# Larger transfers and a doubled output tile in a transformer decoder layer

## The chip, the cores and the metric

The kernel runs on one core of one Trainium2 chip. The metric is the device time of one execution in microseconds (us).

## The reference

One decoder layer: causal self-attention, cross-attention to a context of 77 rows, and a feed-forward part, each behind a layer norm and with a residual, for a batch of 2, 1024 positions, 256 channels and 16 heads of 16. The scores are divided by `DH ** -0.5`, that is multiplied by 4.

```python
def _mha(xn, kv_src, Wq, bq, Wk, bk, Wv, bv, causal):
    q = jnp.einsum('btc,hcd->bhtd', xn, Wq) + bq[None, :, None, :]
    k = jnp.einsum('bsc,hcd->bhsd', kv_src, Wk) + bk[None, :, None, :]
    v = jnp.einsum('bsc,hcd->bhsd', kv_src, Wv) + bv[None, :, None, :]
    scores = jnp.einsum('bhtd,bhsd->bhts', q, k) / DH ** (-0.5)
    ...
    attn = jax.nn.softmax(scores, axis=-1)
    out = jnp.einsum('bhts,bhsd->bhtd', attn, v)
    return out.transpose(0, 2, 1, 3).reshape(b_, t_, h_ * d_)
xn1 = _ln(x, g1, be1)
x = x + (_mha(xn1, xn1, ..., causal=True) @ W1 + b1)
xn2 = _ln(x, g2, be2)
x = x + (_mha(xn2, encoder_out, ..., causal=False) @ W2 + b2)
xn3 = _ln(x, g3, be3)
return x + jax.nn.relu(xn3 @ Wf1 + bf1) @ Wf2 + bf2
```

## The kernel before

Work comes in stages: layer norm and the projections of q, k and v; the causal attention; the projection by W1, a layer norm and the projection of the cross queries; the cross attention; the feed-forward part.

An attention runs over 8 groups of 4 heads. `q`, `k` and the cross `q` are written to HBM in three bf16 parts (`q_dram`, `k_dram`, `qc_dram`) and read back as stacks: 96 rows, six blocks of 16 channels, block `i` of part `QP[i]` for the queries and `KP[i]` for the keys, so that one bf16 matmul over 96 rows gives the product of the sums. Block loads are `load_blocks`, one transfer of 128 KB for each block of a group; `load_stacks` calls it. There are 3 buffers of stacks in the causal attention (Q and K, 12 transfers for each group) and 5 in the cross attention (Q alone, 6; the keys are loaded once). Three more rows of a stack (`ROWS` to `ROWS_S`) hold the shift, which is minus the row maximum in three bf16 parts.

For each group TensorE first makes all scores in chunks into three banks (L966, with the mask at L970), VectorE reduces them to row maxima (L1194), GpSimd splits the maxima into three parts (`split_shift`), TensorE transposes them (L977), VectorE copies them to `shift_t` (L1207), and SP writes them into the stack (`load_shift`, 3 transfers, L461). Then TensorE makes the scores again from 99 rows with keys on the partitions (`score`, L1003), ScalarE takes the exponential (L779), GpSimd masks the diagonal blocks (L652), and TensorE multiplies by the values (`product`, L1028) into `out_region`. `v_group` holds 16 value columns and 16 columns of ones for each head, so 16 of 32 output rows are heads and the others are row sums.

ScalarE copies `out_region` to `out_t` (`copy_out`, L787) once the transfers out of `out_t` for all groups before have landed. SP takes the row sums (`pack_sums`, L394) and the heads (`pack_heads`, 4 transfers, L402) out of it. For each pair of groups VectorE inverts the sums (`invert_sums`, L1222), SP stores the inverses to HBM (`store_recips`, L469), reads them back spread over 128 partitions (`spread_recips`, L479), and VectorE multiplies the heads by them (`divide_heads`, L1231).

The order of all this is one list, `a.pe`, that every engine walks in its own way: the maxima run 1.35 groups ahead of the scores (2.3 in the cross attention), and `moves` and `load_at` say at which unit of scores SP and VectorE do their steps. In the causal attention a group has 8 units in step 0, sums and heads of the group before are packed at unit 8, inverted and stored after unit 15, divided after unit 31; stack `g + 2` is loaded from the start of group `g`, when the scores of group `g - 1` are done. A wait on an engine holds whatever stands behind it in its list.

Of the kernel before, what the change touches and what calls it, by code (L numbers as in the profile page):

```python
# [26 lines left out]
P = 128  # L27
# [17 lines left out]
ROWS = D * len(QP)  # L45
ROWS_S = ROWS + PARTS
# [16 lines left out]
class Attention:  # L63
# [8 lines left out]
    def __init__(self, causal, keys, buffers, lead, gap, rows):  # L72
# [16 lines left out]

        self.chunks = []  # L90
# [15 lines left out]
        self.load_at = list(range(2 * len(QP))) if causal else list(range(len(QP)))  # L106
        self.order(lead, gap, rows)

    def order(self, lead, gap, rows):
# [27 lines left out]
        for g in range(NG):  # L137
            for u, (ui, h, k) in enumerate(self.units):
                while stream and stream[0][0] <= g + unit_at[u] + lead:
                    use(stream.pop(0)[1])  # L140
                self.pe.append(("score", g, u))
                if u + 1 == len(self.units) or self.units[u + 1][0] != ui:
                    if ui:
                        self.pe.append(("product", g, ui - 1))
                    elif g:
                        self.pe.append(("product", g - 1, self.n_steps - 1))
        for _, what in stream:
            use(what)
        self.pe.append(("product", NG - 1, self.n_steps - 1))
        self.use_at = {what: i for i, what in enumerate(self.uses)}  # L150

# [4 lines left out]
    def unit_index(self, g, ui):  # L156

        return g * len(self.units) + sum(u[0] < ui for u in self.units)
# [14 lines left out]

    def masks(self, g, ui):

        return self.kt * g + sum(len(pieces) for pieces, _ in self.steps[:ui + 1])
# [23 lines left out]
def build(nc, x, w_qkv, w_ctx, w_mid, w_f1, w_f2, ctx_t, cols, rows, out):  # L200
# [10 lines left out]
    with ExitStack() as ctx:  # L211
# [37 lines left out]
        v_group = sb("v_group", [P, 3, TILES, GH, 32])  # L249
        out_t = sb("out_t", [P, T])  # L250
# [79 lines left out]
        class Sems:  # L330
            def __init__(self, pre, a):
# [12 lines left out]
                self.sums_in, self.heads_in = s("sums_in"), s("heads_in")  # L344
# [44 lines left out]
        def pack_sums(eng, s, g):  # L389

            eng.wait_ge(s.out_copied, g + 1)
# [5 lines left out]
        def pack_heads(eng, s, g):  # L397

            eng.wait_ge(s.out_copied, g + 1)
# [9 lines left out]
        def _(sp):  # L409
# [33 lines left out]
            def load_stacks(a, s, g, blks=range(2 * len(QP))):  # L443
                par = g % a.nb

                at_least(sp, s.scores, len(a.units) * (g - a.nb + 1))
                q_blks = [b for b in blks if b < len(QP)]
                load_blocks(q_dram if a.causal else qc_dram, q_stack[:, par, :, :], QP, slice(g, g + 1), s.q_in[par],
                            blks=q_blks)
                if a.causal:  # L450
                    load_blocks(k_dram, k_self[:, par, :, :], KP, slice(g, g + 1), s.q_in[par],
                                blks=[b - len(QP) for b in blks if b >= len(QP)])

            def attention(a, s, lo, hi=None):

                def load_shift(g):
                    sp.wait_ge(s.max_read, a.use_at["shift", g] + 1)
                    for k in range(PARTS):
                        n = GH * TILES
                        dst = q_stack[ROWS + k:ROWS + k + 1, g % a.nb, :, :]  # L460
                        sp.dma_start(dst.rearrange("o h (i t) -> o (h i) t", t=P), shift_t[k * n:(k + 1) * n, :])\  # L461
                            .then_inc(s.shift_in[g % a.nb], 16)
# [19 lines left out]
                for op, *what in a.pe[lo:hi]:  # L482
                    if op == "m" and a.uses[what[0]][0] == "shift":
                        load_shift(a.uses[what[0]][1])
                    if op == "score" and a.behind("packed", *what) is not None:
                        pack_sums(sp, s, a.behind("packed", *what))
                        pack_heads(sp, s, a.behind("packed", *what))
# [9 lines left out]
                    if op == "score" and what[0] and what[1] in a.load_at:  # L497
# [3 lines left out]
                        if a.causal and what[0] == NG - 2 and blk < len(KP):  # L501
# [4 lines left out]
                if hi is None:  # L506
                    if not a.causal:
                        pack_sums(sp, s, NG - 2)
                        pack_heads(sp, s, NG - 2)
                    pack_heads(sp, s, NG - 1)  # L510
# [43 lines left out]
        def _(pool):  # L554
# [60 lines left out]
            def attention(a, s, lo=0, hi=None):  # L615
                def set_v(g):
# [4 lines left out]
                    if a.causal:  # L621
                        at_least(pool, s.pv, a.n_steps * (g - 2))
                        src = v_self[:, g, :, :].rearrange("p i (h d) -> p i h d", d=D)
                        dst = v_group[:, g % 3, :, :, 0:D]
                    else:
                        src = v_ctx[:, :, :].rearrange("p g (h d) -> p g h d", d=D)
                        dst = v_group[0:S_CTX, 0, :, :, 0:D]
# [45 lines left out]
            made(pool.memset(v_group[:, :, :, :, D:32], 1.0))  # L673
# [37 lines left out]
            pool.wait_ge(S2.pv, CROSS.n_steps * NG)  # L711
# [10 lines left out]
        def _(act):  # L722
# [48 lines left out]
            def attention(a, s):  # L771
                def exp(g, u):
                    ui, h, k = a.units[u]
                    unit, width = len(a.units) * g + u, a.unit_width(u)
                    if u == 0 or a.units[u - 1][0] != ui:

                        at_least(act, s.pv, a.n_steps * g + ui - P_SLOTS + 1)
# [5 lines left out]
                def copy_out(g):  # L783
                    act.wait_ge(s.pv, a.n_steps * (g + 1))
                    at_least(act, s.sums_in, 16 * g)
                    at_least(act, s.heads_in, 16 * GH * g)
                    nc.scalar.activation(out_t[:, :], out_region, ACT.Copy).then_inc(s.out_copied, 1)  # L787

                for op, *what in a.pe:
# [4 lines left out]
                    if op == "score" and a.step_end(*what) == 0 and what[0]:  # L794
                        copy_out(what[0] - 1)
                if not a.causal:
                    copy_norm(2 * NCH)
                copy_out(NG - 1)
                pack_sums(act, s, NG - 1)
# [61 lines left out]
        def _(pe):  # L861
# [87 lines left out]
            def attention(a, s, lo, hi=None):  # L949
# [4 lines left out]
                def chunk(use, g, c):  # L954

                    t, h0, nh, s0, w = a.chunks[c]
                    if c == 0 and g == 0 and a.causal:
                        pe.wait_ge(half_in, 16 * len(QP) * 2)
                    elif c == (a.late_chunk if g == 0 else 0):
                        pe.wait_ge(s.q_in[g % a.nb], 16 * len(QP) * (1 + a.causal) * (g // a.nb + 1))  # L960
# [31 lines left out]
                def score(g, u):  # L992
# [3 lines left out]
                    if u == 0:  # L996
                        pe.wait_ge(s.shift_in[g % a.nb], 16 * PARTS * (g // a.nb + 1))
# [11 lines left out]
                def product(g, ui):  # L1009

                    if a.causal:
                        pe.wait_ge(s.masked, a.masks(g, ui))
# [6 lines left out]
                    for i, q0, w, off in a.steps[ui][0]:  # L1019
                        for bank in range(2):  # L1020
                            lo, hi = max(q0, BANK * bank), BANK * (bank + 1)
                            if lo >= hi:
                                continue
                            last = i == a.kt - 1 or a.causal and bank == 0 and i == 3
                            for h in range(GH):
                                v = v_group[0:a.kp, g % 3, i, h, :] if a.causal else v_group[0:a.kp, 0, g, h, :]
                                o = off + lo - q0
                                ins = nc.tensor.matmul(out_region[32 * h:32 * h + 32, lo:hi], v,  # L1028
                                                       probs[0:a.kp, slot, h, o:o + hi - lo],
                                                       start=(i == 0), stop=last, skip_group_check=True)  # L1030
# [48 lines left out]
            pe.wait_ge(S1.out_copied, NG)  # L1079
# [18 lines left out]
            def feed_out(n):  # L1098
                pe.wait_ge(hid_low, (FF // P) * (n + 1))
                if n == 0:  # L1100
                    pe.wait_ge(wf2_halves, 2)
                    pe.wait_ge(S2.out_copied, NG)
# [28 lines left out]
        def _(dve):  # L1131
# [53 lines left out]
            def attention(a, s, lo, hi=None):  # L1185
# [16 lines left out]
                def shift_rows(use, g):  # L1202
                    if g:

                        dve.wait_ge(s.shift_in[(g - 1) % a.nb], 16 * PARTS * ((g - 1) // a.nb + 1))
# [162 lines left out]
```

## Time and profile before

| | us |
|---|---|
| median of 2 runs | 601.63 (600.74 to 602.53) |
| the profiled execution's own time | 604.44 |
| its span in the profile | 602.7 |
| TensorE busy, share of the span | 84% |
| VectorE, ScalarE, GpSimd busy | 55%, 53%, 31% |
| mean granted TensorE clock | 0.904 |
| DMA bytes | 48.13 MB in 41547 packets |

Times within the profile count from the start of the span. Engines: PE is TensorE, PEld its weight loads, DVE VectorE, ACT ScalarE, POOL GpSimd, SP the engine that issues nearly all transfers; SPq and ACTq are their issues. L12 is line 12 of the kernel. Shares are means over stages with different limits, so the rows further down are read by stage.

### The profile page before, as it was taken

Reading aid. Unit: us, or ns where it says so; the run is one execution under the profiler, and the core shown is the slowest. Engines: PE = TensorE matmul, PEld = TensorE weight load, DVE = VectorE, ACT = ScalarE, POOL = GpSimd, SP = SyncE. Lnnn points to the kernel's source line nnn. Section 1 sums busy time; section 2 is a strip of 40 time slices with the busy share of each in tenths; the row PEclk is TensorE's granted clock in tenths of the full one; section 3 lists DMA queues with packets and bytes.
Section 4 is the critical chain, followed back from the end, with each engine's and each line's share of the span. In section 5 each row is a group of like instructions: output and inputs, shape, how many; then the busy total and the mean of one; then the engine's idle time right before and its main releaser. Section 6 shows DMA issues by size and latency. Waiting matters only on the chain.

```text
span 602.7 us, 8878 instructions
## 1 busy us (share of the span) xinstructions
PE 505.8 (84%) x3296; PEld 293.5 (49%) x3296; DVE 332.2 (55%) x645; ACT 317.8 (53%) x614; POOL 186.3 (31%) x288
## 2 busy tenths in 40 slices
PE   1598875999989999999989778639779858999887
PEld 1385642444434443344334344424333547988877
DVE  3166985877876887687733035635341447263440
ACT  3685312776855676577666631336454645354460
POOL 2497950222221222123222531313214254030200
PEclk9999996999997999799999987855675869999999
DMA  8145954043544344346305146873833320101001
GB/s 283 50 145 171 208 142 88 1 73 54 82 81 66 61 73 91 52 73 33 59 4 159 21 141 104 145 138 58 128 63 75 69 58 1 36 1 36 19 17 36
DMA packets 41547, 48.13 MB, mean 80 GB/s; under 512 B 13728, under 2 KB 29856, under 8 KB 41504
## 3 DMA queue, kind: packets, MB, share of 16 engines
q1 hardware_dynamic: 41368, 47.53, 38.3%
q8 instruction: 26, 0.43, 0.4%
q14 instruction: 17, 0.14, 0.1%
q10 hardware_dynamic: 136, 0.03, 0.0%
HBM read 30.66 MB, written 12.03 MB: 71 GB/s over the span
## 4 chain that ended last, share of the span: by engine, by line
PE 59%; DVE 10%; DMA 10%; ACT 7%; SPq 5%; issue 3%; POOL 3%; ACTq 0%; DVEq 0%
PE ps L1028 12%; PE ps L914 11%; PE ps L1003 10%; PE ps L966 9%; PE ps L1115 8%; DVE max_a L1194 5%; PE ps L898 4%; DMA stacks<-shift_t 4%; ACT arena_p L779 3%; DMA recips<-recip_rows 2%; SPq L430 2%; PE ps L988 2%; DVE max_b L1194 2%; PE ps L970 2%; DMA recip_rows<-sums 1%
## 5 line engine op out<-in xcount | busy, mean ns | idle before, releaser
L779 ACT ACTIVATE arena_p<-ps 128x512 f32<-128x512 f32 (+4 forms) x416 | 190.4, 551 | 112.0 <-PE ps L1003 110.1
L1194 DVE TENSOR_REDUCE max_a<-ps 128x1 f32<-128x512 f32 (+4 forms) x280 | 160.0, 621 | 56.9 <-PE ps L966 39.4
L1003 PE MATMUL ps<-stacks 99*128 99x512 bf16 (+2 forms) x448 | 150.9, 371 | 27.7 <-DMA stacks<-shift_t 19.3
L966 PE MATMUL ps<-stacks 96*128 96x77 bf16 (+4 forms) x640 | 143.4, 299 | 15.7 <-DVE max_a L1194 11.6
L966 PEld LDWEIGHTS ps<-stacks 96*128 96x128 bf16 x640 | 58.4, 110 | 82.0 <-DVE max_a L1194 39.8
L1028 PE MATMUL ps<-arena_p,v_group 128*32 128x512 f32 (+4 forms) x896 | 96.8, 553 | 0.5 <-POOL arena_p L652 0.5
L652 POOL TENSOR_SCALAR_AFFINE_SELECT arena_p<-arena_p 128x512 f32<-128x512 f32 x64 | 39.9, 635 | 170.7 <-ACT arena_p L779 170.7
L1003 PEld LDWEIGHTS ps<-stacks 99*128 99x128 bf16 (+1 forms) x448 | 45.8, 108 | 91.7 <-ACT arena_p L779 40.4
L1194 DVE TENSOR_REDUCE max_b<-ps 128x1 f32<-128x384 f32 (+3 forms) x88 | 52.5, 636 | 18.1 <-PE ps L970 18.1
L1174 DVE TENSOR_TENSOR xs<-ps,xs 128x512 f32<-128x512 f32 x24 | 16.4, 689 | 64.0 <-PE ps L914 43.6
L914 PE MATMUL ps<-wf2r,hid_r 128*128 128x256 f32 x384 | 47.2, 284 | 4.9 <-DVE hid_r L1307 3.8
L970 PE MATMUL ps<-maskb,identb 128*128 128x128 bf16 x256 | 50.9, 225 | 0.0
L597 POOL TENSOR_TENSOR xs<-xs,row 128x256 f32<-128x256 f32 x48 | 39.2, 851 | 33.3 <-DVE xn L1149 33.3
L914 PEld LDWEIGHTS ps<-wf2r,hid_r 128*128 128x128 f32 x384 | 46.4, 192 | 6.0 <-DVE hid_r L1307 4.5
L848 ACT ACTIVATE hid_r<-ps,col 128x512 fp32r<-128x512 f32 x32 | 22.0, 688 | 51.3 <-PE ps L1115 48.7
L1115 PE MATMUL ps<-xn_r,wf_high 128*128 128x512 f32 x128 | 41.8, 409 | 6.7 <-DVE xn_r L1300 6.7
L1028 PEld LDWEIGHTS ps<-arena_p,v_group 128*32 128x32 f32 (+1 forms) x896 | 24.3, 115 | 36.8 <-issue 30.9
L1307 DVE TENSOR_TENSOR hid_r<-arena_p,hid_r 128x512 fp32r<-128x512 f32 x32 | 27.9, 875 | 23.7 <-ACT arena_p L851 23.6
L868 PE MATMUL ps<-identf,xn 128*128 128x128 f32 x96 | 17.7, 340 | 26.0 <-ACT xn L808 11.6
L606 POOL TENSOR_TENSOR parts<-arena_p,parts 128x512 bf16<-128x512 f32 (+1 forms) x26 | 29.1, 1148 | 26.5 <-ACT parts L760 26.4
L1157 DVE SCALAR_TENSOR_TENSOR arena_p<-ps,col,parts 128x512 f32<-128x512 f32 (+1 forms) x26 | 18.5, 721 | 31.7 <-ACT parts L753 31.7
L753 ACT ACTIVATE parts<-ps,col 128x512 bf16<-128x512 f32 (+1 forms) x26 | 17.0, 662 | 28.8 <-PE ps L898 28.6
(70 smaller groups left out, 516.8 us busy)
## 6 DMA issues: line engine op xcount, KB each, us to landing
stacks<-qc_parts SPq DMA_DIRECT2D x48, 128.0 KB, 4.5
stacks<-q_parts SPq DMA_DIRECT2D x42, 128.0 KB, 4.5
stacks<-k_parts SPq DMA_DIRECT2D x42, 128.0 KB, 5.2
arena_h<-out_t SPq DMA_DIRECT2D x64, 64.0 KB, 2.4
recips<-recip_rows SPq DMA_DIRECT2D x8, 512.0 KB
q_parts<-parts SPq DMA_DIRECT2D x8, 384.0 KB, 2.6
k_parts<-parts SPq DMA_DIRECT2D x8, 384.0 KB, 2.8
qc_parts<-parts SPq DMA_DIRECT2D x8, 384.0 KB, 2.7
```

The source lines that it names most:

```text
L597: ins = pool.tensor_tensor(xt, xt, row[:, r, :], ALU.add)
L606: pool.tensor_tensor(p[:, 2, :], rest[:, u % 4, 0:width], p[:, 1, :], ALU.subtract)\
L652: pool.affine_select(out=blk, in_=blk, compare_op=ALU.is_ge, fill=0.0, base=0, pattern=[[0, GH], [1, P]], channel_multiplier=-1).then_inc( ...
L779: nc.scalar.activation(probs[0:a.kp, a.probs_slot(g, ui), h, k * BANK:k * BANK + width], ps[0:a.kp, unit % S_BANKS, 0:width], ACT.Exp, sca ...
L914: ins = nc.tensor.matmul(acc[:, j, :], lhs_t(k, j), rhs(k), start=(k == 0), stop=(k == n_k - 1))
L966: ins = nc.tensor.matmul(m_bank(use)[:, o:o + w], q_stack[0:ROWS, g % a.nb, h, t * P:(t + 1) * P], k_rows(ROWS, g, h, s0, s0 + w), start=T ...
L970: ins = nc.tensor.matmul(m_bank(use)[:, o + w - P:o + w], identb[:, :], maskb[:, :], start=False, stop=True)
L1003: ins = nc.tensor.matmul(ps[0:keys, unit % S_BANKS, lo - k * BANK:hi - k * BANK], k_rows(ROWS_S, g, h, i * P, i * P + keys), q_stack[:, g ...
L1028: ins = nc.tensor.matmul(out_region[32 * h:32 * h + 32, lo:hi], v, probs[0:a.kp, slot, h, o:o + hi - lo], start=(i == 0), stop=last, skip_ ...
L1115: ins = nc.tensor.matmul(ps[:, 2 + u % 4, :], wf1r[hw][:, kc, f * P:(f + 1) * P], xn_r[:, hx, k % 2, kc, :], start=(i == 0), stop=(i == le ...
L1194: nc.vector.tensor_reduce(dst, m_bank(use)[:, 0:nh * w].rearrange("p (h w) -> p h w", h=nh), AX.X, ALU.max).then_inc(s.max_read, 1)
L1307: nc.vector.tensor_tensor(hid_r[:, LO, f, :], full[:, (U_H + u) % 2, :], hid_r[:, HI, f, :], ALU.subtract).then_inc(hid_low, 1)
```

## The change

- Stacks: blocks of the same part, or of consecutive parts, are loaded together. The queries' blocks come as runs of 3, 2 and 1 (`Q_RUNS`), each from one part read several times by a zero-stride dimension; the keys' as runs of parts 0 to 2, 0 to 1 and 0 (`K_RUNS`). To make a stack's row one piece of 8 KB in HBM, the channels of a group are permuted on the host (`by_channel`) to channel-major order. A causal stack takes 6 transfers for 12, a cross stack 3 for 6. `load_at` spreads them over units 0 to 5 (cross: 0, 2, 4). Group 0 of the causal attention is still loaded in halves, block by block.
- Shift rows: 1 transfer for 3.
- Heads: ones and values alternate in `v_group`, so that the heads of a group are every second partition of `out_t`: 1 transfer for 4.
- `out_t` has two halves, and `copy_out` waits for the transfers of group `g - 2`; `v_group` has 2 buffers for 3, and `set_v` waits for the products of group `g - 2` where it waited for those of `g - 3`.
- `pieces`, `product_at` and `n_copies` say the same order as before in another form.

```diff
+Q_RUNS = [(0, 0, 3), (3, 1, 2), (5, 2, 1)]
+K_RUNS = [(0, 0, 3), (3, 0, 2), (5, 0, 1)]
...
-        self.load_at = list(range(2 * len(QP))) if causal else list(range(len(QP)))
+        self.load_at = list(range(2 * len(Q_RUNS))) if causal else list(range(0, 2 * len(Q_RUNS), 2))
...
-        v_group = sb("v_group", [P, 3, TILES, GH, 32])
-        out_t = sb("out_t", [P, T])
+        v_group = sb("v_group", [P, 2, TILES, GH, 32])
+        out_t = sb("out_t", [P, 2, T])
...
             eng.dma_start(sums[r0:r0 + GW, :],
-                          out_t[D::2 * D, :].rearrange("h (s c) -> h s c", c=sums.shape[1])).then_inc(s.sums_in, 16)
+                          out_t[1::2 * D, g % 2, :].rearrange("h (s c) -> h s c", c=sums.shape[1]))\
+                .then_inc(s.sums_in[g % 2], 16)
...
-            for h in range(GH):
-                eng.dma_start(heads_out[r0 + h * D:r0 + (h + 1) * D, g // 2, :],
-                              out_t[2 * D * h:2 * D * h + D, :]).then_inc(s.heads_in, 16)
+            eng.dma_start(heads_out[r0:r0 + GW, g // 2, :],
+                          out_t[0::2, g % 2, :])\
+                .then_inc(s.heads_in[g % 2], 16)
...
-                                 src[which[blk], gs, :, lo:hi].rearrange("g (h d) t -> d (g h) t", d=D))\
+                                 src[which[blk], gs, :, lo:hi].rearrange("g (d h) t -> d g h t", d=D))\
...
+            def load_run(src, dst, g, arrived, blk, part, n, same):
+
+                rows_of = src[part:part + (1 if same else n), g, :, :].rearrange("p (d h) t -> p d (h t)", d=D)
+                sp.dma_start(dst[blk * D:(blk + n) * D, :, :].rearrange("p h t -> p (h t)"),
+                             rows_of.to_broadcast([n, D, GH * T]) if same else rows_of).then_inc(arrived, 16)
+
-            def load_stacks(a, s, g, blks=range(2 * len(QP))):
+            def load_stacks(a, s, g, runs=range(2 * len(Q_RUNS))):
...
+                for n in runs:
+                    if n < len(Q_RUNS):
+                        load_run(q_dram if a.causal else qc_dram, q_stack[0:ROWS, par, :, :], g, s.q_in[par],
+                                 *Q_RUNS[n], True)
+                    elif a.causal:
+                        load_run(k_dram, k_self[0:ROWS, par, :, :], g, s.q_in[par], *K_RUNS[n - len(Q_RUNS)], False)
...
-                    for k in range(PARTS):
-                        n = GH * TILES
-                        dst = q_stack[ROWS + k:ROWS + k + 1, g % a.nb, :, :]
-                        sp.dma_start(dst.rearrange("o h (i t) -> o (h i) t", t=P), shift_t[k * n:(k + 1) * n, :])\
-                            .then_inc(s.shift_in[g % a.nb], 16)
+                    sp.dma_start(q_stack[ROWS:ROWS_S, g % a.nb, :, :].rearrange("k h (i t) -> k (h i) t", t=P),
+                                 shift_t[:, :]).then_inc(s.shift_in[g % a.nb], 16)
...
-                        at_least(pool, s.pv, a.n_steps * (g - 2))
-                        dst = v_group[:, g % 3, :, :, 0:D]
+                        at_least(pool, s.pv, a.n_pieces * (g - 1))
+                        dst = v_group[:, g % 2, :, :, 0::2]
...
-                    at_least(act, s.sums_in, 16 * g)
-                    at_least(act, s.heads_in, 16 * GH * g)
+                    if n == 0:
+                        at_least(act, s.sums_in[g % 2], 16 * (g // 2))
+                        at_least(act, s.heads_in[g % 2], 16 * (g // 2))
...
+    def by_channel(a):
+
+        return a.reshape(-1, NG // B, GH, D).transpose(0, 1, 3, 2).reshape(a.shape[0], H * D)
```

## Rows read from the trace of the kernel before

**Rows 1.** Stages: length, PE, PEld, DVE, ACT, POOL busy, PEclk, DMA share, GB/s.
```profile
155.40:189.10 33.70, 30.97 (x230) 13.37 (x233) 24.66 (x43) 20.46 (x47) 6.70 (x14) 0.90 0.42 73
189.10:217.10 28.00, 27.94 (x229) 12.31 (x228) 22.51 (x41) 20.04 (x46) 6.69 (x14) 1.00 0.39 68
217.10:250.40 33.30, 31.01 (x229) 13.29 (x231) 24.58 (x43) 20.38 (x46) 6.69 (x14) 0.90 0.42 74
```
**Rows 2.** TensorE in time: start, length, engine, line, operation [idle before, releaser].
```profile
99.24 0.61 PE L1003 MATMUL ps<-stacks 99*128 99x512 bf16 x1 [5.59 <-DMA stacks<-shift_t]
...
173.98 0.22 PE L966 MATMUL ps<-stacks 96*128 96x128 bf16 x1
...
180.93 0.50 PE L966 MATMUL ps<-stacks 96*128 96x384 bf16 x1 [2.67 <-DVE max_a L1194]
```
**Rows 3.** SP's issues in time order, causal group 2.
```profile
155.45 2.65 SPq L430 DMA_DIRECT2D stacks<-q_parts  x6
...
162.74 0.61 SPq L394 DMA_DIRECT2D sums<-out_t  x1
...
166.56 1.99 SPq L430 DMA_DIRECT2D stacks<-k_parts  x4
168.60 0.42 SPq L469 DMA_DIRECT2D recip_rows<-sums  x1
```
**Rows 4.** SP's issues and TensorE in time order, cross attention.
```profile
360.51 6.63 SPq L430 DMA_DIRECT2D stacks<-qc_parts  x12
...
380.42 5.83 SPq L430 DMA_DIRECT2D stacks<-qc_parts  x12
...
378.34 3.02 PE L966 MATMUL ps<-stacks 96*128 96x77 bf16 x32 [1.50 <-DVE max_a L1194]
...
395.92 0.65 PE L1003 MATMUL ps<-stacks 99*77 99x512 bf16 x1 [4.46 <-DMA stacks<-shift_t]
...
406.79 0.65 PE L1003 MATMUL ps<-stacks 99*77 99x512 bf16 x1 [5.03 <-DMA stacks<-shift_t]
```
**Rows 5.** DMA view of 172.5 to 179.2, one recips transfer: GB/s in 40 slices, packets.
```profile
GB/s 0 0 0 0 0 0 0 0 98 171 122 98 147 196 147 171 147 98 147 122 122 147 122 122 122 122 122 122 147 122 25 73 98 0 0 0 0 0 0 0
DMA packets 136, 0.52 MB, mean 78 GB/s; under 512 B 8, under 2 KB 8, under 8 KB 136
```
**Rows 6.** The page's DMA queues: ACT's queue, with its two sums transfers.
```profile
q10 hardware_dynamic: 136, 0.03, 0.0%
```
**Rows 7.** DMA views of 150.7 to 154 and 454.9 to 461.9: us to landing.
```profile
stacks<-shift_t SPq DMA_DIRECT2D x3, 8.0 KB, 1.8
...
stacks<-shift_t SPq DMA_DIRECT2D x3, 8.0 KB, 5.6
```
**Rows 8.** DMA view of 478.2 to 479.4: packets by size, and issues.
```profile
DMA packets 39, 0.16 MB, mean 133 GB/s; under 512 B 0, under 2 KB 0, under 8 KB 39
...
sums<-out_t SPq DMA_DIRECT2D x1, 16.0 KB
```
**Rows 9.** DMA view of 318.9 to 334: GB/s while the feed-forward weights load.
```profile
GB/s 65 130 130 65 130 43 195 369 456 391 477 380 364 380 391 385 363 347 350 347 231 0 0 0 0 0 0 0 0 0 0 0 0 0 0 0 0 0 0 0
```
**Rows 10.** SP's issues in time order, ahead of the causal attention.
```profile
63.44 3.26 SPq L430 DMA_DIRECT2D stacks<-q_parts  x6
...
77.30 0.38 SPq L426 DMA_DIRECT2D q_parts<-parts  x1
...
86.34 2.83 SPq L430 DMA_DIRECT2D stacks<-q_parts  x6
```
**Rows 11.** ScalarE, VectorE and GpSimd in time.
```profile
81.43 0.39 ACT L753 ACTIVATE parts<-ps,col 128x154 bf16<-128x154 f32 x1 [6.89 <-PE ps L898]
...
166.57 0.54 DVE L1222 RECIPROCAL sums<-sums 128x64 f32<-128x64 f32 x1
...
134.42 0.61 POOL L628 COPY v_group<-arena_v 128x512 f32<-128x512 f32 x1
```
**Rows 12.** ScalarE's waits: us in total, times, longest.
```profile
ACT out_t L787 <- DMA arena_h<-out_t: 15.9, 4, 5.9
```

More of the change, by code:

```diff
@@ L141, in order, with first_unit, pieces_to @@
                 self.pe.append(("score", g, u))
[L142 to L146, printed above, removed]
+                for lag, n in self.product_at.get(u, []):
+                    if g >= lag:
+                        self.pe.append(("product", g - lag, n))
         for _, what in stream:
             use(what)
-        self.pe.append(("product", NG - 1, self.n_steps - 1))
+        self.pe.append(("product", NG - 1, self.n_pieces - 1))
         self.use_at = {what: i for i, what in enumerate(self.uses)}
+    def first_unit(self, ui):
+        return sum(u[0] < ui for u in self.units)
+    def pieces_to(self, step):
+        g, ui = divmod(step, self.n_steps)
+        return self.n_pieces * g + sum(p[0] <= ui for p in self.pieces)
     def unit_width(self, u):
@@ L156, in unit_index @@
     def unit_index(self, g, ui):
-        return g * len(self.units) + sum(u[0] < ui for u in self.units)
+        return g * len(self.units) + self.first_unit(ui)
     def behind(self, what, g, u):
@@ L500, in attention @@
                             load_stacks(a, s, what[0] - 1 + a.nb, [blk])
-                        if a.causal and what[0] == NG - 2 and blk < len(KP):
+                        if a.causal and what[0] == NG - 2:
                             sp.wait_ge(S1.scores, len(a.units) * (NG - 2))
@@ L671, in attention @@
                             set_v(what[0] + 1)
-            made(pool.memset(v_group[:, :, :, :, D:32], 1.0))
+            made(pool.memset(v_group[:, :, :, :, 1::2], 1.0))
             def low_half(k):
@@ L794, in attention @@
                     if op == "score" and a.step_end(*what) == 0 and what[0]:
-                        copy_out(what[0] - 1)
+                        copy_out(what[0] - 1, 0)
                 if not a.causal:
                     copy_norm(2 * NCH)
-                copy_out(NG - 1)
-                pack_sums(act, s, NG - 1)
+                for n in range(a.n_copies):
+                    copy_out(NG - 1, n)
+                pack_sums(act, a, s, NG - 1)
             def apply_norm(k):
@@ L1007, in score, with product @@
                     ins.then_inc(s.scores, 1)
-                def product(g, ui):
+                def product(g, n):
+                    ui, parts_of = a.pieces[n]
+                    tiles = a.steps[ui][0]
                     if a.causal:
-                        pe.wait_ge(s.masked, a.masks(g, ui))
+                        pe.wait_ge(s.masked, a.kt * g + tiles[-1][0] + 1)
                     else:
@@ L1018, in product @@
                     slot = a.probs_slot(g, ui)
[L1019 to L1030, printed above, removed]
+                    for m, bank in parts_of:
+                        i, q0, w, off = tiles[m]
+                        lo, hi = max(q0, BANK * bank), BANK * (bank + 1)
+                        last = i == a.kt - 1 or a.causal and bank == 0 and i == 3
+                        for h in range(GH):
+                            v = v_group[0:a.kp, g % 2, i, h, :] if a.causal else v_group[0:a.kp, 0, g, h, :]
+                            o = off + lo - q0
+                            ins = nc.tensor.matmul(out_region[32 * h:32 * h + 32, lo:hi], v,
+                                                   probs[0:a.kp, slot, h, o:o + hi - lo],
+                                                   start=(i == 0), stop=last, skip_group_check=True)
                     ins.then_inc(s.pv, 1)
@@ L1078, in _ @@
             turn_norm(NCH + 1)
-            pe.wait_ge(S1.out_copied, NG)
+            pe.wait_ge(S1.out_copied, SELF.n_copies * NG)
             qc(0)
```

86 lines of the change are left out of this document (49 added, 37 removed).

## The prediction

> **What bounds the kernel now.** I read the busy time by stage first. In the causal attention TensorE is busy in nearly every microsecond of an ordinary group: 27.94 of 28.00 us at full clock. Groups 2 and 4 take 33.7 and 33.3 us; the row of group 2 shows clock 0.90 and nearly 3 idle us [rows 1]. So two groups lose 5.7 and 5.3 us, 11.0 together, and the rest of this part is bound by TensorE. TensorE's own list shows where: 5.59 us idle ahead of the first score, for the shift rows, and 2.67 us in group 2, for a maximum on VectorE [rows 2]. VectorE was then held by the reciprocals, which come last in a chain of transfers that SP issues one by one [rows 3]. In the cross attention TensorE waits about 5 us for shift rows in each of its first two groups [rows 4]. So what counts is when a transfer lands: the stacks before the first maximum of their group, the shift rows before the group's first score, the row sums before the reciprocal.
>
> **How many DMA engines a transfer gets.** One recips transfer is 0.52 MB in 136 packets, of which 8 are under 512 B: 128 rows of 4 KB and 8 closing packets [rows 5]. Its source is [8 rows, 16 copies, 1024], its destination 128 partitions. ACT's queue ran two sums transfers, source [4, 16, 64], destination 64 partitions, of 64 packets of 256 B each: 136 packets in all are 2 x (64 + 4) [rows 6]. So a transfer whose one side leads with 8 closes on 8 engines, and one that leads with 4 on 4. Read on: the leading dimension of the narrower side sets the engines. The new stack runs lead with 3, 2 and 1: the first source is [3, 16, 4096] for 48 partitions, the second [2, 16, 4096] for 32, the third has 16 rows. I count 3, 2 and 16 engines, where each 128 KB block now leads with 16 on both sides. The shift rows, [3, 32, 128], get 3. Heads lead with 64 and keep 16; the sums keep 4.
>
> The Trainium skill says so too, in "DMA: Bandwidth & Descriptors", section "Rules for kernel authors": a leading zero-stride broadcast of c copies confines the whole DMA to at most c engines. It speaks against this change; the 8 closing packets agree, and by it the sum below stays as it is.
>
> Transfers in one engine's queue wait for each other. Shift rows land in 1.8 us alone, but in 5.6 us when issued behind a recips transfer [rows 7]. And the narrow ones use the same engines: a sums transfer issued at the start of a 1.2 us window, while recips moves, shows not one packet under 512 B in it, only 39 packets of recips and heads [rows 8], although recips leaves eight engines free. So I put the 3, 2 and 4 engines on the same few.
>
> The same page, section "Why a DMA increments its semaphore by 16 and not by 1", has the lowest-numbered engines carry such a transfer; no row names an engine. By it the sum stays; were the engines to go round, it would be the second rival's.
>
> **The price of a stack.** A run on 3 engines is 384 KB, one on 2 is 256 KB: 128 KB per engine in both. Upper price: recips moves 0.52 MB in 25 of 40 slices of 6.7 us, 4.2 us, on 8 engines: 15.6 GB/s each, so 8.4 us per 128 KB [rows 5]. Lower price: the feed-forward weights move at 350 to 390 GB/s on 16 engines, up to 24 GB/s each, so 5.5 us [rows 9]. I take 8.4 for the first run, a broadcast like recips that starts while all its engines are busy, and 5.5 for the others, nearer the weights' plain rows. On the busiest engine a causal stack (Q and K) is 8.4 + 3 x 5.5 + 0.8 for the two wide runs = 25.7 us (bounds 22.8 and 34.4), a cross stack (Q alone) 8.4 + 5.5 + 0.4 = 14.3 (11.4 to 17.2). Start and landing add the 1.8 us of a lone shift transfer.
>
> **Part by part, causal.** *Start.* Stack 1 is issued at 63.44 [rows 10] and holds its engines until 63.44 + 27.5 = 90.9. The store at 77.30 queues behind it, and ScalarE's 81.43 step needs that buffer back [rows 10, 11]: 9.5 us late, with the context projection, the maxima and the issue of stack 2 (86.34) behind it. The first shift rows then queue behind stack 2: 86.34 + 9.5 + 27.5 + 0.5 for their own 32 packets per engine = 123.9, where TensorE now starts at 99.24 [rows 2]. Plus 25 (19 to 42).
>
> *Groups 1, 3, 5.* Loads start at a group's start; the first maximum that needs them comes 173.98 - 155.45 = 18.5 us later (shown in group 2) [rows 2, 3]. The stack lands after 27.5: 9.0 us of stall each, 27 together (6.1 to 17.7 each).
>
> *Groups 2, 4.* SP issues the sums at 162.74, behind the loads [rows 3]. They now land near 155.45 + 27.5 = 183.0, and VectorE stands at the reciprocal from 166.57 [rows 11], with every later maximum queued behind it; TensorE runs on for about 1.5 us, until its three banks are full. 14.9 us each, 30 together (12.0 to 23.6 each). The stack has landed by then and adds nothing. In group 6 no stack is loaded.
>
> *Clock.* Group 2's 2.67 us of idleness made it 5.7 us longer, so a stall costs some 3 us more at the reduced clock; five stalls, 15. What leaves: the 11.0 us of groups 2 and 4, since after the sums the queue is empty, the loads of K no longer stand between sums and store (1.99 us of issue) and the store (168.60) no longer queues behind them [rows 3]. Together 27 + 30 + 15 - 11 = 61 (46 to 104).
>
> **Cross.** Stacks 0 and 1 are issued at 360.51. The first maximum of group 1, 20 of 32 matmuls into the row at 378.34, is at 380.2 [rows 4]. Stack 0 lands at 376.6, in time; stack 1 needs 11.4 more (no fresh start) and lands at 388.0: 7.8 late. Stacks 2 and 3, issued from 380.42, follow in the same queue until 388.0 + 22.8 = 410.8, and the shift rows of group 0 behind them: first score near 411.5 for 395.92. Stack 4 waits for stores that queue there as well: 411 + 1.8 + 14.3 = 427, shift rows behind it 427.5 for 406.79, so 20.7 late [rows 4]. Stacks 5 to 7 alternate with shift rows at 14 us a stack against groups of some 9, partly covered by five buffers. I take 22 (12 to 48).
>
> **The rest.** Doubling out_t: ScalarE waits 15.9 us in 4 stops for the heads [rows 12]. Inside the cross attention shift rows come later anyway; one mean stop, 4.0, leaves the way into the feed-forward: minus 4 (0 to minus 6). set_v waits for one more group of products. Nothing: TensorE issues that last product right behind the scores of step 0, and the mask just ahead of the copy at 134.42 [rows 11] already waits for their exponentials; without that cover the masks queued on GpSimd, and the products behind them, would move by the difference. The strided write of v_group, even at double its 0.61 us, lies in GpSimd's idle time. SP issues 6 runs for 12 blocks, 1 for 4 heads, 1 for 3 shift rows: it waits more, and frees nothing that ends last.
>
> **Sum.** 25 + 61 + 22 - 4 = 104, bounds 71 and 194. The profiled execution took 604.44 us, so 708; from the median, 601.63, it is 706 (673 to 796). A measurement of this kernel tells about 2% from no change.
>
> **Rivals.** *Spread over all 16 engines as now* (chance 0.10): a stack needs no more than today's, the 11.0 us go, 4 go with out_t, SP's shorter issue (six fewer at 0.44, as 2.65 for six [rows 3], ahead of a shift row) gives about 2 at the start, and half of the 10 us that TensorE idles for shift rows in cross groups 0 and 1 goes, with as much again at the reduced clock: 27 less, 575, faster. Place: the queue ahead of shift rows and sums; it decides if a stack lands within 18.5 us of its issue. For it: less issue time, four times longer packets. Against it: 8 and 4 closing packets.
>
> The Trainium skill, same page and section "Rules for kernel authors", says to coalesce many small transfers, since under 64 KB one pays mostly overhead; by that this rival would hold. No row shows it for these sizes.
>
> *Narrow, but each run on other engines* (0.06): the runs go side by side, the longest takes 8.4 + 1.8 plus some 2.7 of issue = 13, inside 18.5; only the 11.0 go: 590, within 2%. Against it the sums row of [rows 8].
>
> *All narrow runs at the pace of recips* is the upper bound, 796, part of the forecast.
>
> **How the numbers follow.** The forecast holds 0.80, the rivals 0.10 and 0.06, and 0.04 is for gains and losses mixed to near zero or for times above 796. Low end 640: under the lower bound, since several waits may overlap more than I add; high end 790. Below lies 0.16, above some 0.03. Faster 0.12, same 0.04, slower 0.84.
>
> **What would show it.** Right: closing packets of 3, 2 and 16 for a stack; long stretches of loads at some 30 to 70 GB/s; shift rows and sums with 10 us and more to landing; VectorE waiting for sums in groups 2 and 4, TensorE for stacks in 1, 3 and 5; first score near 124. Wrong: loads at 130 GB/s with 16 closing packets each, and ordinary 28 us groups.

## The result, and the profile after

The changed kernel takes 725.58 us (median of 11 runs, 719.04 to 732.07) beside 602.41 for the kernel before: ratio 1.204, 95% interval 1.199 to 1.209. The profiled execution has a span of 724.0 us for 602.7, so 121.3 us more.

The chain that ended last (shares of the span by what it waited for or worked on), and the count of DMA packets, both from the page of the kernel after:

```profile
PE 41%; DMA 36%; ACT 7%; DVE 7%; POOL 5%; issue 2%; SPq 0%; ACTq 0%; DVEq 0%
...
DMA packets 29768, 48.11 MB, mean 66 GB/s; under 512 B 7518, under 2 KB 24414, under 8 KB 27614
```

The same bytes as before moved in fewer and larger packets (29768 for 41547), and DMA, 10% of the chain on the page of before, is now 36%. TensorE in time order, after (start, length, operation, idle before it and what ended that):

```profile
127.40 0.61 PE L1034 MATMUL ps<-stacks 99*128 99x512 bf16 x1 [19.57 <-DMA stacks<-shift_t]
...
183.00 0.27 PE L997 MATMUL ps<-stacks 96*128 96x128 bf16 x1 [9.62 <-DMA stacks<-k_parts]
...
224.04 0.61 PE L997 MATMUL ps<-stacks 96*128 96x512 bf16 x1 [14.81 <-DVE max_b L1225]
271.04 0.27 PE L997 MATMUL ps<-stacks 96*128 96x128 bf16 x1 [10.11 <-DMA stacks<-k_parts]
310.69 0.61 PE L997 MATMUL ps<-stacks 96*128 96x512 bf16 x1 [14.68 <-DVE max_b L1225]
355.88 0.27 PE L997 MATMUL ps<-stacks 96*128 96x128 bf16 x1 [8.91 <-DMA stacks<-k_parts]
...
498.51 0.65 PE L1034 MATMUL ps<-stacks 99*77 99x512 bf16 x1 [9.56 <-DMA stacks<-shift_t]
517.25 0.65 PE L1034 MATMUL ps<-stacks 99*77 99x512 bf16 x1 [13.21 <-DMA stacks<-shift_t]
...
544.08 0.42 PE L997 MATMUL ps<-stacks 96*128 96x77 bf16 x4 [4.77 <-DMA stacks<-qc_parts]
564.76 0.65 PE L1034 MATMUL ps<-stacks 99*77 99x512 bf16 x1 [2.94 <-DMA stacks<-shift_t]
595.83 1.97 PE L896 MATMUL ps<-identf,xn 128*128 128x128 f32 x8 [1.48 <-ACT arena_p L802]
608.41 1.19 PE L1146 MATMUL ps<-xn_r,wf_high 128*128 128x512 f32 x2 [7.04 <-DVE xn_r L1333]
```

The first row answers to 99.24 in [rows 2]; the rows at 498.51 and 517.25 to those at 395.92 and 406.79 in [rows 4]. Odd groups wait for the stack itself, even groups for VectorE, and VectorE's list says for what (the first of the two answers to 166.57 in [rows 11], which had no wait):

```profile
223.01 0.55 DVE L1254 RECIPROCAL sums<-sums 128x64 f32<-128x64 f32 x1 [16.31 <-DMA sums<-out_t]
...
309.67 0.55 DVE L1254 RECIPROCAL sums<-sums 128x64 f32<-128x64 f32 x1 [16.17 <-DMA sums<-out_t]
```

SP issues those sums behind the stack from 195.49, and VectorE gets them 20.2 us after the issue:

```profile
202.79 0.60 SPq L411 DMA_DIRECT2D sums<-out_t  x1
```

Groups 1 and 2 by stage (columns as in [rows 1], whose first row is group 2):

```profile
154.68:195.49 40.81, 31.13 (x229) 13.46 (x233) 22.79 (x41) 20.47 (x46) 6.78 (x14) 0.83 0.17 47
195.49:242.23 46.74, 31.18 (x229) 13.08 (x233) 24.42 (x43) 20.60 (x46) 6.74 (x14) 0.82 0.18 53
```

Group 1 took 28.3 us before (clock 1.00, DMA share 0.42); it is 12.5 longer, 9.6 of it the stall and 2.9 more busy time at clock 0.83. The stack that is late there, by slices of 0.74 us from its issue (first row: tenths of the 16 DMA engines that are busy):

```profile
DMA  0022615413122993011121211111111111010000
GB/s 0 0 33 100 178 22 145 112 33 100 45 59 69 262 72 34 11 78 78 67 100 67 89 78 61 78 45 56 56 45 67 45 45 67 38 57 22 22 17 0
```

After the heads' burst (262) the load trickles, mostly at 45 to 100 GB/s, until 28 us after its issue, and one tenth of the engines is busy, at times two; 3 of 16 would be 0.19. The same delay shows at the start, in ScalarE's step that stood at 81.43 in [rows 11]:

```profile
93.47 0.39 ACT L774 ACTIVATE parts<-ps,col 128x154 bf16<-128x154 f32 x1 [17.39 <-DMA q_parts<-parts]
```

### The profile page after: what moved, and what is told of

It is laid out like the page before. It is cut to its first block, busy times and chain, and to the rows that moved or that the text cites. A ratio compares the mean times of both kernels' runs of the same rounds, so it can differ in the third digit from the quotient of the medians.

```text
span 724.0 us, 8738 instructions
## 1 busy us (share of the span) xinstructions
PE 518.0 (72%) x3296; PEld 299.3 (41%) x3296; DVE 333.2 (46%) x645; ACT 319.7 (44%) x614; POOL 186.3 (26%) x288
## 2 busy tenths in 40 slices
DMA packets 29768, 48.11 MB, mean 66 GB/s; under 512 B 7518, under 2 KB 24414, under 8 KB 27614
## 4 chain that ended last, share of the span: by engine, by line
PE 41%; DMA 36%; ACT 7%; DVE 7%; POOL 5%; issue 2%; SPq 0%; ACTq 0%; DVEq 0%
DMA stacks<-k_parts 10%; DMA stacks<-shift_t 9%; PE ps L942 8%; PE ps L1059 8%; DMA stacks<-qc_parts 7%; DMA sums<-out_t 6%; PE ps L1146 6%; PE ps L1034 6%; PE ps L997 6%; ACT arena_p L802 3%; DVE max_a L1225 3%; PE ps L926 3%; DMA q_parts<-parts 2%; PE ps L1019 2%; POOL stacks L718 1%
## 5 line engine op out<-in xcount | busy, mean ns | idle before, releaser
L997 PE MATMUL ps<-stacks 96*128 96x77 bf16 (+4 forms) x640 | 147.6, 309 | 87.1 <-DVE max_b L1225 30.0
L997 PEld LDWEIGHTS ps<-stacks 96*128 96x128 bf16 x640 | 60.3, 115 | 155.1 <-issue 69.1
L1059 PE MATMUL ps<-arena_p,v_group 128*32 128x512 f32 (+4 forms) x896 | 102.5, 581 | 0.5 <-POOL arena_p L673 0.5
L1001 PE MATMUL ps<-maskb,identb 128*128 128x128 bf16 x256 | 53.2, 233 | 0.0
L1254 DVE RECIPROCAL sums<-sums 128x64 f32<-128x64 f32 x8 | 4.4, 550 | 64.3 <-DMA sums<-out_t 64.3
```

Of the source, the lines that this page charges most:

```text
L997: ins = nc.tensor.matmul(m_bank(use)[:, o:o + w], q_stack[0:ROWS, g % a.nb, h, t * P:(t + 1) * P], k_rows(ROWS, g, h, s0, s0 + w), start=T ...
L1001: ins = nc.tensor.matmul(m_bank(use)[:, o + w - P:o + w], identb[:, :], maskb[:, :], start=False, stop=True)
```

## The experiments

Each ran beside the kernel before on the same chip; ratios are to that. Line numbers differ by a few between kernels.

**1. All runs back to blocks of 16 rows.**

```diff
-Q_RUNS = [(0, 0, 3), (3, 1, 2), (5, 2, 1)]
-K_RUNS = [(0, 0, 3), (3, 0, 2), (5, 0, 1)]
+Q_RUNS = [(i, p, 1) for i, p in enumerate(QP)]
+K_RUNS = [(i, p, 1) for i, p in enumerate(KP)]
```

> The changed kernel, but each stack comes in blocks of 16 rows of 8 KB again (12 transfers for Q and K, 6 for Q alone, each led by 16) in place of the runs led by 3 and 2; the doubled output tile, the single heads and shift transfers, the interleaved V and the new layout stay. Theory (a run is carried by as many DMA engines as it leads with): the six waits of TensorE and VectorE for stacks and row sums in the causal groups go, the first score comes near 99 again in place of 127, the cross attention ends as early as before, and what the rest of the change is worth is left over: about 585 us (570 to 600). Rival (the cost sits in the rest of the change: 8 KB rows, the shift rows in one narrow transfer, the heads read over every second partition): the waits stay where they are, 700 us or more.

593.8 us, ratio 0.983 (0.974 to 0.993). The first score is at 100.70, no row of the causal groups waits for a stack, so the loss sits in the runs and not, as the rival had it, in the rest. Its packets:

```profile
DMA packets 31418, 48.12 MB, mean 81 GB/s; under 512 B 9168, under 2 KB 26064, under 8 KB 29264
```

This counts the engines, if a transfer closes with one packet on each engine that carries it, as the prediction read [rows 5, 6]; no row names an engine. The transfers of the two kernels differ only in 22 sets of runs (Q in 7 causal and 8 cross stacks, K in 7). Six blocks close with 6 x 16 = 96 packets; runs that lead with 3, 2 and 16 close with 21. The difference, 75 x 22 = 1650, is exactly 9168 - 7518.

**2. Only Q in blocks**, K narrow (the first line of that diff alone).

> The changed kernel with only the Q runs undone (six blocks led by 16 each); K still comes in runs led by 3, 2 and 1. Theory (engines by the leading dimension, and transfers that share the few engines add up): the cross attention loads Q alone, so its 30 us go in full; a causal stack lands some 20 us after its issue in place of 28, so TensorE's stalls of 9 to 10 us in groups 1, 3 and 5 fall to about 2, VectorE's waits of 16 for the sums to about 8, and the first score comes some 16 us earlier: about 640 us (615 to 665). Rival (the broadcast of Q is cheap and K is what is slow, or the engines take the two sets of runs side by side): the causal part keeps its stalls within 2 us, and only the cross attention moves or nothing does: 690 to 725.

653.16 us, 1.083 (1.072 to 1.094). TensorE:

```profile
113.92 0.61 PE L1034 MATMUL ps<-stacks 99*128 99x512 bf16 x1 [12.50 <-DMA stacks<-shift_t]
...
200.55 0.61 PE L997 MATMUL ps<-stacks 96*128 96x512 bf16 x1 [9.31 <-DVE max_b L1225]
241.48 0.26 PE L997 MATMUL ps<-stacks 96*128 96x128 bf16 x1 [5.02 <-DMA stacks<-k_parts]
```

The first score comes 13.5 us earlier, odd stalls halve (5.0 where I expected 2), the reciprocal waits 10.8 (I expected 8), and from its second first score to its end the cross attention takes 65.7 us, where the changed kernel needs 78.6. Each of the two alone costs less than both, so K's narrow runs and Q's stand in each other's way: on the same engines, or one behind the other in SP's queue.

**3. The same K runs, led by 48, 32 and 16.** K's parts are stored group by group, so that part and row have one stride:

```diff
-    k_dram = nc.dram_tensor("k_parts", (PARTS, NG, GW, T), BF16).ap()
+    k_dram = nc.dram_tensor("k_parts", (NG, PARTS, GW, T), BF16).ap()
...
+                        sp.dma_start(k_self[blk * D:(blk + nr) * D, par, :, :].rearrange("p h t -> p (h t)"),
+                                     k_dram[g, part:part + nr].rearrange("p (d h) t -> (p d) (h t)", d=D))\
```

> The changed kernel with K's parts stored group by group, so that the same three K runs (the same rows, bytes and count) lead with 48, 32 and 16 in place of 3, 2 and 1; the stores of K's parts become two transfers of 64 partitions each, eight more in all, in the projection. Q stays in runs led by 3, 2 and 1. Theory (engines by the leading dimension): K's runs close with 16 packets each and take about as long as in the kernel before, the stack lands some 20 us after its issue, the odd groups' stalls fall to about 2, the waits for sums to about 8, the start gains some 16 and the cross attention keeps its 30: about 668 us (645 to 690). Rival (size and number of the transfers or the 8 KB rows make the time, whatever dimension leads): within 1% of the changed kernel, 718 to 733.

682.51 us, 1.131 (1.123 to 1.140).

```profile
DMA packets 30085, 48.11 MB, mean 71 GB/s; under 512 B 7835, under 2 KB 24731, under 8 KB 27931
```
```profile
116.33 0.61 PE L1041 MATMUL ps<-stacks 99*128 99x512 bf16 x1 [13.20 <-DMA stacks<-shift_t]
...
239.13 0.26 PE L1004 MATMUL ps<-stacks 96*128 96x128 bf16 x1 [3.68 <-DMA stacks<-k_parts]
```

Rows, bytes and number of K's loads are those of the changed kernel. The leading dimension differs, and with it the place of K's parts in HBM and eight more stores; 43 us go. Closing packets: 7 x (48 - 21) + 8 stores x 16 = 317, and 7835 - 7518 = 317. For Q no run tells the leading 3 from the repeated reading of one part. But K repeats nothing and Q reads no second part; what both have in common is the small leading dimension.

**4. Q in blocks and K led by 48, 32, 16** (2 and 3 together).

> Q in six blocks of 16 rows as in the kernel with every run undone, K in three runs that lead with 48, 32 and 16 (K's parts stored group by group, eight more stores): all other parts of the change stay. If the leading dimension alone made the loss, wide K runs are as good as six K blocks, and three fewer issues per stack cost nothing: 594 us, within 1% of the kernel with all stacks in blocks (588 to 600). Rival (a run of 48 rows of 8 KB is slow for its length as well: K in wide runs kept odd-group stalls of 3 us that K in narrow runs had at 5): the causal groups keep stalls and the time stays over 606.

593.29 us, 0.988 (0.981 to 0.994): no stall for a stack is left in the causal groups. With 2, 3 and the changed kernel this is a square (narrow: led by 3, 2 and 16; wide: by 16 or more): both wide 593, K narrow 653, Q narrow 683, both narrow 726. K costs 60, Q 89, both together 132, somewhat less than the sum. Beside experiment 1, which has K in blocks, the causal part is 3.0 us shorter (235.1 for 238.1), and the first score, behind the eight more stores, comes 2.6 later (103.33 for 100.70).

**5. The row sums from ScalarE's queue.**

```diff
+                        if not a.causal:
+                            pack_sums(sp, a, s, a.behind("packed", *what))
...
                         copy_out(what[0] - 1, 0)
+                        if a.causal:
+                            pack_sums(act, a, s, what[0] - 1)
```

> The changed kernel with the causal row sums issued from ScalarE's own queue, right behind the copy they read, in place of SP's; stacks as changed. Theory A (the sums wait first in, first out behind the stack's runs in SP's queue, while another queue of the same engines is served in turn): the sums land 2 to 4 us after their issue, VectorE's waits of 16 us for them go, and the stalls in groups 2 and 4 fall from 15 to the 9 or 10 that the stack itself costs in the odd groups: some 10 us less, about 714 us (708 to 720). Theory B (the few engines are simply busy until the stack is in, whatever queue asks): the sums land as late as now, no change, 722 to 729.

720.0 us, 1.193 (1.183 to 1.204), an interval that overlaps the changed kernel's. The trace tells more:

```profile
199.37 0.55 ACTq L411 DMA_DIRECT2D sums<-out_t  x1
...
210.51 0.55 DVE L1257 RECIPROCAL sums<-sums 128x64 f32<-128x64 f32 x1 [6.91 <-DMA sums<-out_t]
...
227.44 1.23 DVE L1267 TENSOR_TENSOR arena_h<-arena_h,recips 128x1024 f32<-128x1024 f32 x1 [5.04 <-DMA recips<-recip_rows]
```

The wait falls from 16.3 to 6.9, and the sums come 11.1 us after their issue for 20.2: most of the wait was the order within SP's queue. From a queue of their own they should have come in 2 to 4 by theory A, so the rest is put down to the busy engines, and both theories hold in part. The first part agrees with the Trainium skill, "DMA: Bandwidth & Descriptors", section "Queues, rings and completion order", by which an engine takes turns between the queues that have work for it. But the next link, the spread of the reciprocals, is now late, VectorE waits 5.0 for it, and TensorE behind VectorE. TensorE's waits for ScalarE's exponentials also grow, from 3.2 to 8.7 us. From first score to the end of the causal part only 2.1 us are gained (304.4 to 302.3); 3.4 lie in the start, which the edit doesn't touch.

**6. The rest undone, narrow runs kept**: shift rows in three transfers, heads in four, one output tile. The layout in HBM and V's interleaved columns in two buffers stay.

> The complement of the first experiment: the narrow runs stay (with the layout they need and V's interleaved columns in two buffers), while shift rows in three transfers, heads in four and the single output tile come back. Theory (the runs alone lose the time, the other parts together win some 9 us): 602 + 123 + 9 = 734 us (725 to 745). Rival (the single shift transfer, on the same few engines as the runs, has a share in the loss): 715 us or less.

729.13 us, 1.208 (1.198 to 1.219). Without those three parts the loss is that of the whole change.

**7. What is left over.** Four kernels take apart the small gain of experiment 1. First the blocks with three shift transfers:

```diff
+                    for k in range(PARTS):
+                        n = GH * TILES
+                        dst = q_stack[ROWS + k:ROWS + k + 1, g % a.nb, :, :]
+                        sp.dma_start(dst.rearrange("o h (i t) -> o (h i) t", t=P), shift_t[k * n:(k + 1) * n, :])\
```

> All stacks in blocks of 16 rows again, and the shift rows also undone: three transfers of one row each in place of one that leads with 3. Theory (the shift transfer, 3 engines and 24 KB, is too small to matter by itself; it was late for what was queued ahead of it): TensorE's waits for shift rows at the first score, 6.7 us, and in the cross attention, 3.3 and 6.2, stay within 1 us, 594 us (590 to 597). Rival (the narrow shift transfer costs its own 1 to 2 us in front of every group that waits for it, three waits in all, and some at the reduced clock): 588 us or less.

601.51 us, 0.9995 (0.995 to 1.004). Neither theory foresaw this: without the single shift transfer nothing of the gain remains. Then the blocks with one output tile (`out_t[..., 0, :]` throughout, and `copy_out` waits for group g - 1):

> All stacks in blocks of 16 rows again, and one output tile in place of two: ScalarE's copy waits again until sums and heads of the group before are out. Theory of the prediction (the second tile is worth one mean stop ahead of the feed-forward, 4 us): 598 us (596 to 600). Rival 1 (the way into the feed-forward is set by the row sums, the reciprocals and the spread of them, not by ScalarE's stop, as the tail of the changed kernel suggests): within 1.5 us of 594. Rival 2 (the 9 us that are left over against the kernel before are all the second tile's): 603.

598.64 us, 0.996 (0.991 to 1.001). This is the theory's figure, but it was reckoned from 594, and experiment 1 run again (below) gives 597.5. And, from the other side, the kernel before with the single shift transfer alone (that diff turned round), then with the doubled output tile as well:

> The kernel before with one edit: the shift rows in one transfer that leads with 3, in place of three. Theory (two issues fewer on SP's queue ahead of each group's first score are what the blocks version had over its twin with three shift transfers): the stretch from the context layer norm to the end of the cross attention gets 4 to 7 us shorter, 597 us (594 to 600). Rival (it pays only together with the new layout, whose stack blocks take less of the queue): 602 within 1.5 us.

597.47 us, 0.988 (0.980 to 0.996).

> The kernel before with two edits: the single shift transfer, and the output tile doubled (V in two buffers to make room); old layout, old stack blocks, heads in four transfers. Theory (these two are all that is good in the change): 593.5 us (591 to 597). Rival (the rows of 8 KB are a part of the gain): 598 or more.

597.03 us, 0.990 (0.986 to 0.994). Last, experiment 1 again:

> The first experiment (all stacks in blocks of 16 rows, the rest of the change kept) once more beside the kernel before, in more rounds and on the same chip as the single edits: 593.5 us, ratio 0.983 to 0.987. If it comes out above 0.99, the gain of the rest of the change is not settled by the first run.

597.47 us, 0.990 (0.982 to 0.998): a gain, but 1% and not 1.7%. One edit of the whole change, the single shift transfer, gives as much alone as everything but the runs. SP's issues of the shift rows, kernel of experiment 1 and its twin with three transfers (ns minimum, median, maximum):

```profile
L482 SPq DMA_DIRECT2D stacks<-shift_t x16: 727/783/892, 92.3 to 444.2; - x16
```
```profile
L485 SPq DMA_DIRECT2D stacks<-shift_t x48: 502/590/1154, 93.5 to 453.9; - x48
```

0.78 us in place of 3 x 0.59 = 1.77: one microsecond of SP's time less, 16 times. Alone in the queue, the shift rows of causal group 2 are also through sooner, in the same two kernels (slices of 0.1 us; the issue is at 0.03 and 0.07 us of the window):

```profile
GB/s 0 0 0 0 0 0 0 0 0 0 0 0 0 0 23 51 56 54 54 8 0 0 0 0 0 0 0 0 0 0 0 0 0 0 0 0 0 0 0 0
```
```profile
GB/s 0 0 0 0 0 0 0 0 0 0 0 0 8 57 18 0 0 0 0 46 36 0 0 0 0 33 44 5 0 0 0 0 0 0 0 0 0 0 0 0
```

That this is the cause of the 1% is argued from these rows, not shown. The intervals don't separate the second output tile from nothing.

**8. A mended version**: experiment 4 with three shift transfers and the sums from ScalarE's queue.

> The mended version: Q in blocks of 16 rows, K in runs that lead with 48, 32 and 16, shift rows in three transfers, and the causal row sums issued from ScalarE's queue; doubled output tile, single heads transfer and layout stay. The gains should add only where each wait was the last: against the blocks alone the sums leave some 2 to 3 us in groups 2 and 4 and the shift rows 0 to 2: about 590 us (584 to 596), faster than the kernel before by 2%. Rival (the sums issue on ScalarE, 0.55 us each, holds the exponentials, and the extra stores of K delay the start): 597 or more.

609.77 us, 1.016 (1.010 to 1.023), slower than before. ScalarE in group 2, in this kernel and in that of experiment 4:

```profile
166.42 1.08 ACT L824 ACTIVATE out_t<-ps 128x1024 f32<-128x1024 f32 x1
167.53 0.55 ACTq L414 DMA_DIRECT2D sums<-out_t  x1
168.18 3.60 ACT L813 ACTIVATE arena_p<-ps 128x512 f32<-128x512 f32 x8 [0.68 <-PE ps L1047]
```
```profile
164.94 1.08 ACT L820 ACTIVATE out_t<-ps 128x1024 f32<-128x1024 f32 x1
165.87 3.72 ACT L809 ACTIVATE arena_p<-ps 128x512 f32<-128x512 f32 x8
```

VectorE at the reciprocal of that group, again in this kernel and in that of experiment 4:

```profile
175.72 0.55 DVE L1267 RECIPROCAL sums<-sums 128x64 f32<-128x64 f32 x1 [3.96 <-DMA sums<-out_t]
```
```profile
171.43 0.55 DVE L1261 RECIPROCAL sums<-sums 128x64 f32<-128x64 f32 x1 [1.46 <-DMA sums<-out_t]
```

From first score to the end the causal part takes 247.8 us for 235.1. TensorE idles 8.1 us more in it (19.0 for 10.9) and is busy 4.5 longer for the same work. The rival named a part of the loss: TensorE's waits for ScalarE's exponentials grow from 3.3 to 8.7 us, behind 0.55 us of issue per group. And the sums saved nothing here: with wide stacks in SP's queue they come 8.2 us after an issue from ScalarE's queue and 5.4 after one from SP's, and TensorE's waits for VectorE's maxima grow from 2.2 to 5.7. No run has the sums from ScalarE's queue as its one edit on wide stacks; the three shift transfers alone left the causal part of experiment 7 at 238.8 us, for 238.1 in experiment 1.

## Why the prediction held, and where it did not

*The mechanism* held: 706 was predicted, 725.6 came, within 640 to 790. The closing packets come out exactly as the leading dimension has them (experiments 1 and 3). The Trainium skill, "DMA: Bandwidth & Descriptors", section "Rules for kernel authors", has an outermost dimension under 16 confine the engines, and the count agrees.

*That the narrow transfers share their engines* had a weak support: the view of [rows 8] ends 1.2 us after the issue of the sums, too early to tell. Even the lone transfers of experiment 7 show their first packet 1.1 to 1.4 us after the issue, and in the kernel before small packets are there when the view goes on for 0.8 us more (478.2 to 480.2):

```profile
DMA packets 95, 0.24 MB, mean 121 GB/s; under 512 B 38, under 2 KB 38, under 8 KB 95
```

So the row decided nothing, for the forecast or against the second rival. What speaks for shared engines came later: sums from a queue of their own that still took 11.1 us (experiment 5).

*The start*: +25 predicted, +28.2 measured (99.24 to 127.40). The store lands later than reckoned, so stack 2 goes out at 98.38 for 95.8.

*Groups 1, 3, 5*: 9.0 each predicted; 9.62, 10.11 and 8.91. *Groups 2, 4*: 14.9 each; 14.81 and 14.68, with the reciprocal as the culprit. From first score to the next stage's first layer norm (343.38 to 431.77, less the start) the groups cost 60.2 for a predicted 61. Group by group it fits as well: group 1 grew by 12.5 us for 9.0 + 3, group 2 by 13.0 for 14.9 + 3 - 5.7. With quick stacks, however, of the 11.0 us of groups 2 and 4 only 5.8 go (123.3 to 117.6 us from the first reciprocal to the third, before and in experiment 1); as a price in the first rival that term was too large.

*Cross attention*: 22 predicted, 30.1 measured; this term was mis-sized. With the 88.4 us lost by then taken off, the first scores of groups 0 and 1, forecast for 411.5 and 427.5, came at 410.1 and 428.9. What I left next to nothing for, 1.3 of the 22 us, is "Stacks 5 to 7 alternate with shift rows ... partly covered by five buffers": from the second of these scores to the end the stretch takes 78.6 us for 70.6, 8.0 more, with the stalls of 4.77 and 2.94 above in it. That five buffers don't cover stacks of 14 us against groups of 9 is my reading of these stalls; no run changes the number of buffers.

*The rest*: this step failed. The second output tile was to save 4 us ahead of the feed-forward. The stretch into it, from the end of the cross attention to the first matmul of the feed-forward, grew by 1.4 (12.6 for 11.2). In the blocks with one tile (experiment 7) ScalarE waits 13.3 us for heads and with two not at all, and yet the stretch is 12.75 beside 12.60: the tile doesn't move it. VectorE's list names what is late there, before and after:

```profile
481.61 1.23 DVE L1231 TENSOR_TENSOR arena_h<-arena_h,recips 128x1024 f32<-128x1024 f32 x1 [5.43 <-DMA recips<-recip_rows]
...
600.80 1.22 DVE L1264 TENSOR_TENSOR arena_h<-arena_h,recips 128x1024 f32<-128x1024 f32 x1 [6.16 <-DMA recips<-recip_rows]
```

The spread of the reciprocals ends that stage, whatever ScalarE waited for earlier. Why the stretch grew stays open; with two tiles it also comes out at 10.4 us (experiments 3 and 5). The tail as a whole is 2.8 longer (128.2 for 125.3), its mean clock 0.92 for 0.95. And "frees nothing that ends last", of SP's fewer issues, was wrong for the shift rows: they are worth about 1% as soon as no stack hides it.

*The sum*: 104 for 121.3; the 17 missing are 3 at the start, 8 in the cross attention and 7 in the tail, less 1 in the groups.

*The rivals.* "Spread over all 16 engines" is the kernel of experiment 1, and would have taken 594 to 597, not the 575 I gave it: half of the 11 us was not to be had, nor the 2 at the start (first score at 100.70 for 99.24), and of out_t's 4 no run shows any clear of noise. "Each run on other engines" reckoned with 13 us for a stack; they took 28, and in experiments 2 and 3 fewer narrow runs cut the stalls to a half and less. Its chance of 0.06 lay within 2%, so the 0.04 for "same" was less than the prediction's own rivals add up to.

## What to carry to other kernels

Before merging transfers, look at the leading dimension of both sides: here a load that leads with 3 closed with 3 packets however many rows lay inside, and one whose part and row share a stride could lead with 48 at the same size. Count the small closing packets in the profile; in these runs they tell narrow from wide. Then look at what is queued behind the slow transfer, since more than half of TensorE's added waiting in the attention was for 16 KB of sums (29 us, by way of VectorE) and 24 KB of shift rows (29), not for the stacks themselves (48). A transfer issued from a busy engine's queue may skip that line, but its issue time is taken from the engine, and where the line was short it came later (experiment 8).

## What the runs showed of the hardware

A narrow transfer can be the quicker way for a few rows: one for the three shift rows (99 packets, 3 of them closing) was through 2.0 us after its issue, three for a row each (144 packets, 48 closing) 2.7 us after the first issue (experiment 7). Larger runs brought nothing in all: K in three wide runs (593.3) and in six blocks (593.8) take the same time, with 3.0 us gained in the causal part and 2.6 lost ahead of it (experiment 4). The Trainium skill's advice to coalesce ("DMA: Bandwidth & Descriptors", "Rules for kernel authors") speaks of transfers under 64 KB; the blocks have 128 KB, and here it was no reason to merge. And a stall costs more than its length: 9.6 us idle made group 1 12.5 us longer.
